# Latent attention with three gated layers: rotary additions, splits and output product later in a software pipeline

### What is the reference?

```python
def _layernorm(x, axis=-1, eps=1e-05):
    m = jnp.mean(x, axis=axis, keepdims=True)
    v = jnp.var(x, axis=axis, keepdims=True)
    return (x - m) / jnp.sqrt(v + eps)
...
    # _L0_attn_a_ref: B, S = 8, 256; 16 heads; D_NOPE, D_ROPE, D_V = 128, 64, 128
        q_latent = _layernorm(hidden_states @ q_a_w.T, q_a_ln_w, q_a_ln_b)
        q_nope = (q_latent @ q_b_w.T).reshape(B, S, N_HEADS, D_NOPE)
        q_rope = (q_latent @ q_rope_w.T).reshape(B, S, N_HEADS, D_ROPE)
        kv_mixed = hidden_states @ kv_a_w.T
        kv_latent, k_rope = (kv_mixed[..., :KV_LORA], kv_mixed[..., KV_LORA:])
        kv_latent = _layernorm(kv_latent, kv_a_ln_w, kv_a_ln_b)
        kv_dec = (kv_latent @ kv_b_w.T).reshape(B, S, N_HEADS, D_NOPE + D_V)
        k_nope, v = (kv_dec[..., :D_NOPE], kv_dec[..., D_NOPE:])
        k_rope = k_rope[:, :, None, :]
        q_rope = _apply_rope(q_rope, cos, sin)      # x * c + _rotate_half(x) * s
        k_rope = _apply_rope(k_rope, cos, sin)
        q = jnp.concatenate([q_nope, q_rope], axis=-1)
        k = jnp.concatenate([k_nope, jnp.broadcast_to(k_rope, (B, S, N_HEADS, D_ROPE))], axis=-1)
        scale = 1.0 / math.sqrt(D_NOPE + D_ROPE)
        scores = jnp.einsum('bqhd,bkhd->bhqk', q, k) * scale
        probs = jax.nn.softmax(scores, axis=-1)
        attn = jnp.einsum('bhqk,bkhd->bqhd', probs, v)
        attn = attn.reshape(B, S, N_HEADS * D_V)
        return attn @ o_w.T
...
    x = x + _L0_attn_a_ref(_layernorm(x, axis=-1), ...)
    x = x + _L0_ffn_ref(_layernorm(x, axis=-1), gate_cp, up_cp, down_cp)   # inner size 1024, spline weights
    x = x + _L0_attn_b_ref(_layernorm(x, axis=-1), ...)                    # gated product, inner size 512
    x = x + _L0_ffn_ref(_layernorm(x, axis=-1), gate_cp, up_cp, down_cp)
    return x
```

### Which lines change?

It moves calls in the engines' lists and removes or adds no work. `rope_sum` runs for step n + 3 instead of n + 4, `q_split` for n + 2 instead of n + 3, `q_rest` for n + 1 instead of n + 2. `us_split` stays in its step but goes to its end, `us_rest` goes to the front of the next step, and `output` comes two steps after where it was. In even steps `key_scores` stands in front of `values` on TensorE, and the exponentials in front of `u_copy` on ScalarE. On GpSimd `tap_sum` and `rope_sum` stand in front of the small operations and of `normalise`; on VectorE `residual` and `z_norm` come later; on the transfer queue `inverses_out` goes in front of `swap`.

```diff
--- before.py
+++ after.py
@@ -457,15 +457,15 @@
                     latents(t, 1, 1)
                 if s == 6 and b + 2 < NB:
                     latents(t, 2, 0)
-                if n % 2 == 0 and 0 <= n // 2 - 1 < GROUPS:
-                    values(n // 2 - 1)
                 if n < LAST:
                     key_scores(n, 0)
                     key_scores(n, 1)
+                if n % 2 == 0 and 0 <= n // 2 - 1 < GROUPS:
+                    values(n // 2 - 1)
                 if n == 3:
                     turn_k(t, 1)
-                if n % 2 == 1 and 0 <= (n - 5) // 2 < GROUPS - 2:
-                    output((n - 5) // 2)
+                if n % 2 == 1 and 0 <= (n - 7) // 2 < GROUPS - 3:
+                    output((n - 7) // 2)
                 if n == 1:
                     latents(t, 1, 0)
                 if n == 3:
@@ -477,6 +477,7 @@
                 if s == 7 and b + 2 < NB:
                     latents(t, 2, 1)
                 if n == LAST:
+                    output(GROUPS - 3)
                     turn_mx(Step(0, 0), 0)
                 for u in units_at(n):
                     turn_unit(u)
@@ -702,10 +703,8 @@
                     split_q(t, 1)
                 if 2 <= n <= PAIRS // 2 + 1:
                     output_weights(n - 2)
-                if n % 2 == 1 and 0 <= (n - 5) // 2 < GROUPS - 2:
-                    us_split((n - 5) // 2)
-                if n + 3 < LAST:
-                    q_split(n + 3)
+                if n + 2 < LAST:
+                    q_split(n + 2)
                 if s == 5 and b + 2 < NB:
                     split_x(t, 2)
                 if s == 2 and 1 <= b < NB - 1:
@@ -718,15 +717,17 @@
                     x_norm(t, 1)
                 if s == 2 and b >= 1 and b + 2 < NB:
                     x_norm(t, 2)
+                if n < LAST:
+                    exps(n, 0)
+                    exps(n, 1)
                 if n % 2 == 0 and s < TAPS and n < LAST:
                     tap_products(t, s)
                 if n % 2 == 0 and 0 <= n // 2 - 1 < GROUPS:
                     u_copy(n // 2 - 1)
-                if n < LAST:
-                    exps(n, 0)
-                    exps(n, 1)
                 if n % 2 == 1 and s < TAPS and n < LAST:
                     tap_products(t, s)
+                if n % 2 == 1 and 0 <= (n - 5) // 2 < GROUPS - 2:
+                    us_split((n - 5) // 2)
                 if n == 3:
                     split_k(t, 1)
                     x_norm(t, 2)
@@ -783,7 +784,7 @@
             query_weights(1, 1)
             for q in range(LEAD):
                 q_nope(t0, q, (Q, U, ST0, ST1)[q])
-            for n in range(3):
+            for n in range(2):
                 q_split(n)
             for n in range(LAST + 1):
                 step(n)
@@ -924,8 +925,10 @@
                 b, s = divmod(n, PAIRS)
                 t = Step(b, b)
                 more = b + 2 < NB
-                if s == 4 and b >= 1:
-                    residual(b - 1)
+                if n % 2 == 0 and 0 <= (n - 6) // 2 < GROUPS - 2:
+                    us_rest((n - 6) // 2)
+                if n + 1 < LAST:
+                    q_rest(n + 1)
                 if n == 1:
                     split_x(t, 1)
                 if n == 2:
@@ -934,12 +937,8 @@
                     maxima(n + 1, 0)
                 if n == 4:
                     split_q(t, 1)
-                if s == 0 and 1 <= b < NB - 1:
-                    z_norm(t, 1, 1)
                 if s == 5 and more:
                     split_x(t, 2)
-                if s == 7 and more:
-                    z_norm(t, 2, 0)
                 if n == 0:
                     x_stats(t, 1)
                     x_aggregate(t, 1, None)
@@ -956,16 +955,18 @@
                     values_weights()
                 if 2 <= n <= PAIRS // 2 + 1:
                     output_weights(n - 2)
-                if n % 2 == 1 and 0 <= (n - 5) // 2 < GROUPS - 2:
-                    us_rest((n - 5) // 2)
-                if 2 <= n + 2 < LAST:
-                    q_rest(n + 2)
                 if s == 2 and 1 <= b < NB - 1:
                     split_k(t, 1)
                 if n == 2:
                     z_stats(t, 1, 1)
                 if s == 3 and 1 <= b < NB - 1:
                     split_q(t, 1)
+                if s == 0 and 1 <= b < NB - 1:
+                    z_norm(t, 1, 1)
+                if s == 7 and more:
+                    z_norm(t, 2, 0)
+                if s == 6 and 1 <= b:
+                    residual(b - 1)
                 if n == 2:
                     z_norm(t, 1, 1)
                 if n == 3:
@@ -1115,7 +1116,6 @@
             q_rest(0)
             for i in range(TT):
                 maxima(0, i)
-            q_rest(1)
             dve.wait_ge(x1_loaded, 16)
             for n in range(LAST + 1):
                 step(n)
@@ -1206,6 +1206,10 @@
                 more = b + 2 < NB
                 if n == 0:
                     x_rsqrt(t, 1)
+                if 2 <= s <= TAPS and n < LAST:
+                    tap_sum(t, s - 1)
+                if n + 3 < LAST:
+                    rope_sum(t, s + 3)
                 if n == 2:
                     z_affine(t, 1, 0)
                     z_rsqrt(t, 1, 1)
@@ -1216,12 +1220,6 @@
                     z_affine(t, 2, 0)
                 if s == 0 and 1 <= b < NB - 1:
                     z_affine(t, 1, 1)
-                if 2 <= s <= TAPS and n < LAST:
-                    tap_sum(t, s - 1)
-                if n % 2 == 0 and 0 <= (n - 4) // 2 < GROUPS - 1:
-                    normalise((n - 4) // 2)
-                if n + LEAD < LAST:
-                    rope_sum(t, s + LEAD)
                 if n == 1:
                     z_rsqrt(t, 1, 0)
                 if n == 3:
@@ -1230,6 +1228,8 @@
                     z_rsqrt(t, 2, 0)
                 if s == 7 and more:
                     z_rsqrt(t, 2, 1)
+                if n % 2 == 0 and 0 <= (n - 4) // 2 < GROUPS - 1:
+                    normalise((n - 4) // 2)
                 if n == 0:
                     values_weights(2)
                 if n == LAST - PAIRS + 2:
@@ -1263,7 +1263,7 @@
             query_weights_rope(0)
             query_weights_rope(1)
             values_weights(0)
-            for q in range(LEAD):
+            for q in range(3):
                 rope_sum(t0, q)
             values_weights(1)
             for n in range(LAST + 2):
@@ -1357,10 +1357,10 @@
                 if n + 1 < LAST:
                     max_rows(n + 1, 0)
                     max_rows(n + 1, 1)
+                if n % 2 == 1 and 0 <= (n - 3) // 2 < GROUPS:
+                    inverses_out((n - 3) // 2)
                 if n + LEAD < LAST:
                     swap(n + LEAD)
-                if n % 2 == 1 and 0 <= (n - 3) // 2 < GROUPS:
-                    inverses_out((n - 3) // 2)
                 if n % 2 == 0 and 0 <= (n - 2) // 2 < GROUPS:
                     sums_in((n - 2) // 2)
                 if n % PAIRS == PAIRS - 1 and n < LAST:
```

### What does the profiler show before the change?

How to read it: one execution, slowest core, us unless ns; L and a number is a source line. 1 busy time by engine, 2 the same in 40 slices (tenths; PEclk the granted TensorE clock), 3 DMA queues, 4 the chain that set the end, 5 groups by cost and what they waited for, 6 DMA issues and landing times.

```text
span 854.6 us, 13090 instructions
## 1 busy us (share of the span) xinstructions
PE 762.8 (89%) x4412; PEld 632.7 (74%) x4412; DVE 504.3 (59%) x1000; ACT 384.3 (45%) x728; POOL 276.3 (32%) x252
## 2 busy tenths in 40 slices
PE   8886878888888889887988889999999999999997
PEld 7764665766676667666666678888878888888886
DVE  3675667566677776866868553453556565345333
ACT  2345548365466474755756542323313333232322
POOL 6645455455456555554647210000000000000000
PEclk9887989788899998999999999999999999999999
DMA  9610131311311313113231121000000000000000
GB/s 271 203 20 22 30 101 33 93 40 45 85 40 41 100 39 94 41 42 93 47 101 46 45 82 55 1 0 0 1 1 1 0 1 1 2 25 16 9 25 25
DMA packets 51370, 40.95 MB, mean 48 GB/s; under 512 B 32304, under 2 KB 40112, under 8 KB 51056
## 3 DMA queue, kind: packets, MB, share of 16 engines
q1 hardware_dynamic: 49472, 36.21, 15.9%
q10 hardware_dynamic: 1840, 4.00, 1.3%
HBM read 26.16 MB, written 2.23 MB: 33 GB/s over the span
## 4 chain that ended last, share of the span: by engine, by line
PE 64%; DVE 15%; DMA 6%; issue 6%; POOL 3%; SPq 3%; ACT 3%; DVEq 0%; ACTq 0%; POOLq 0%
PE ps L77 18%; PE ps L78 17%; PE ps L79 17%; DVE negmax L884 3%; DVE sinq L908 3%; DMA turned<-sinq 3%; PE ps L402 3%; DVE Qt L909 3%; DVE Us_lo L796 2%; PE ps L280 2%; PE ps L379 2%; POOL Qt L1152 2%; DMA ctrl_s<-in_ctrl 1%; DMA wqb_s<-in_wqb 1%; SPq L1322 1%
## 5 line engine op out<-in xcount | busy, mean ns | idle before, releaser
L1152 POOL TENSOR_TENSOR Qt<-Qt,turned 128x512 f32<-128x512 f32 x64 | 82.6, 1293 | 147.0 <-DMA turned<-sinq 108.2
L1036 DVE SCALAR_TENSOR_TENSOR htmp<-ps,silu 128x512 f32<-128x512 f32 x64 | 44.3, 692 | 144.9 <-PE ps L79 135.0
L884 DVE TENSOR_REDUCE negmax<-ps 128x2 fp32r<-128x512 f32 x128 | 84.5, 685 | 63.9 <-PE ps L379 63.5
L603 ACT ACTIVATE H_hi<-htmp 128x512 fp32r<-128x512 f32 x80 | 50.6, 632 | 126.8 <-DVE htmp L1036 126.8
L77 PE MATMUL ps<-Bo_hi,Us_hi 128*128 128x256 f32 x128 | 46.3, 362 | 65.0 <-DVE Us_lo L796 65.0
L1241 POOL TENSOR_TENSOR mrstd<-mvare,half 128x4 f32<-128x4 f32 x12 | 16.0, 1332 | 269.5 <-DVE mvare L1013 269.5
L755 ACT ACTIVATE silu<-ps 128x512 f32<-128x512 f32 x80 | 47.9, 598 | 110.4 <-PE ps L79 110.4
L77 PEld LDWEIGHTS ps<-Bo_hi,Us_hi 128*128 128x128 f32 x128 | 30.4, 238 | 78.1 <-DVE Us_lo L796 78.1
L603 ACT ACTIVATE QT_hi<-Qt 128x512 fp32r<-128x512 f32 x64 | 43.1, 674 | 96.0 <-POOL Qt L1152 95.4
L1201 POOL TENSOR_TENSOR rows_s<-rows_s,sprod 128x768 f32<-128x768 f32 x40 | 74.0, 1849 | 2.9 <-ACT sprod L603 2.9
L652 ACT ACTIVATE E<-ps 128x512 f32<-128x512 f32 x128 | 71.6, 591 | 6.5 <-PE ps L79 3.6
(11 more groups left out here) (168 smaller groups left out, 2139.4 us busy)
## 6 DMA issues: line engine op xcount, KB each, us to landing
turned<-sinq SPq DMA_DIRECT2D x128, 64.0 KB, 2.0
rB<-rdram SPq DMA_DIRECT2D x64, 128.0 KB, 2.9
basis_s<-in_basis SPq DMA_DIRECT2D x8, 768.0 KB, 4.8
Wn<-rows_s SPq DMA_DIRECT2D x8, 384.0 KB, 3.3
wo_s<-in_wo ACTq DMA_DIRECT2D x1, 2048.0 KB, 8.7
QT_hi<-negmax SPq DMA_DIRECT2D x128, 1.0 KB, 2.0
out_x<-X SPq DMA_DIRECT2D x4, 512.0 KB, 2.9
wqb_s<-in_wqb SPq DMA_DIRECT2D x2, 768.0 KB, 9.6
```

Of the source, the lines that this page charges most:

```text
L603: return act.activation(dst, src, ACT.Copy, **kw)
L884: dve.tensor_reduce(negmax[:, n % 2, i, :], S1[i].rearrange("p (j k) -> p j k", k=SEQ), AX.X, ALU.max, negate=True).then_inc(max_done, 1)
L1036: dve.scalar_tensor_tensor(htmp[:, j % 2, :], mUP[:, j % 2, :], scalar, silu[:, j % 2, :], ALU.mult, ALU.mult).then_inc(h_done, 1)
L1152: pool.tensor_tensor(dst, dst, turned[:, dq % LEAD, :, :], ALU.add).then_inc(qtok_done, 1)
```

### How long did it take before?

| | before |
|---|---|
| median of 3 runs | 848.28 us (847.81 to 852.87) |
| profiled execution, its own time | 856.43 us |
| its span | 854.6 us |
| mean granted clock of TensorE | 0.945 |
| TensorE busy | 762.8 us (89%) |
| VectorE busy | 504.3 us (59%) |
| ScalarE busy | 384.3 us (45%) |
| GpSimd busy | 276.3 us (32%) |

### What happened to the run time?

The kernel now needs 3.9% less time.

| | before | after |
|---|---|---|
| median | 849.68 us (847.81 to 852.87, 4 runs) | 817.22 us (812.44 to 819.70, 4 runs) |
| ratio to before | | 0.9607 (95% interval 0.9552 to 0.9663) |
| profiled execution, its own time | 856.43 us | 812.44 us |
| its span | 854.6 us | 810.6 us |
| mean granted clock | 0.945 | 0.971 |

A forecast was written before the change was run, and what follows sets the result against it. TensorE, with the most work of all engines in the attention steps, was taken as the bound, with its waits on the path. 848.3 - 61.4 (waits) + 16 (new waits) - 16 (clock) = 787 us, range 762 to 820.

The forecast's parts named there:

- That the wait goes: Attention steps: TensorE's 61.4 us of waits for the latents' low split, ahead of the output product, should nearly all go.
- The clock term: TensorE's attention work at the full granted clock: some 33 us less over 64 steps, half counted, 16 us.
- The term for new waits: VectorE waits for row sums ahead of the next rotary products: 0.5 us in each of 32 step pairs, 16 us.
- The reason given for the new waits: Product of probabilities and latents (1.87 us) runs behind key scores, its copy behind exponentials, so row sums reach VectorE later.
- The forecast's slow case: Late row sums hold up VectorE's query product and maxima 1.87 plus about 1 us per step pair: 92 us, near 879.

### Why the kernel became faster, and by about half of what was forecast

The kernel became 32.5 us faster because TensorE no longer waits for a split that came last on VectorE, and no more than that because VectorE and GpSimd now hold each other up: without the reads of GpSimd's tap additions the changed kernel took 773.9 us instead of 817.2.

**The cause of the gain.** TensorE stood 61.4 us for the low part of the split latents ahead of the output product, and it no longer does: 3.4 us are left. Delaying the output product and the latent splits alone took the kernel from 849.8 to 833.8 us (ratio 0.9808, interval 0.9738 to 0.9877). Delaying the rotary additions and splits alone gave 851.6 to 840.0 us (0.9885, 0.9807 to 0.9963), with the wait still at 62.3 us. The whole change gave 849.7 to 817.2 us (0.9607, 0.9552 to 0.9663).

**That the wait goes was right.** The forecast counted 61.4 us for it, and 58.0 us went (61.4 less 3.4).

**The clock term had about the right size in one pair of executions, and may be half of that.** The forecast gave 16 us for TensorE's work at a higher granted clock, as it no longer stands idle in every pair of steps. In the two profiled executions TensorE's busy time fell by 17.4 us (762.8 to 745.4) and the mean clock rose from 0.945 to 0.971. But the execution of before was a long one for its kernel. The kernel before with a memset in place of the tap additions took as long as the kernel before; its profiled execution of 847.2 us had a mean clock of 0.962 and 752.6 us of TensorE busy time, and beside that the fall is 7.2 us.

**The term for new waits was mis-sized.** The forecast took 16 us for them. But TensorE's time without work fell by 26.6 us only (91.8 to 65.2), while 58.0 us of one wait went: 31.4 us of new waits in the profiled executions, nearly twice as much. Most are waits for VectorE: 12.7 us for the query's rotary product, 10.9 us for the key split (2.8 before), 9.1 us for the key's rotary product. Another 8.7 us have no releaser in the profile. The sum of these terms is the 44.0 us between the two profiled executions (58.0 + 17.4 - 31.4); the medians, whose kernel before was faster than its profiled execution, lie 32.5 us apart. The forecast was 61 us of gain. The time lay inside the range of 762 to 820 us by 2.8 us, and that is owed to the width of the range: nothing in the forecast stood for what filled it.

**The reason given for the new waits was wrong.** The forecast put them on row sums that come later, as their product runs behind the key scores, and VectorE waits for them. That wait was 10.4 us before the change and 11.8 us after it. Putting the product back in front of the key scores, and its copy in front of the exponentials, gave 824.5 us instead of 817.2, so no gain.

**What took the rest is VectorE and GpSimd holding each other up.** The forecast counted every instruction at its old duration and had no term for this. ScalarE now makes the high split of the latents directly behind the tap products, so the tap addition on GpSimd and the low split on VectorE are released together. After the change 19 of the 32 low splits overlapped a tap addition and took 1.87 us in the mean, the other 13 took 0.68; before it, 2 overlapped one. The low split went from 717 to 1389 ns in the mean, the query's split from 846 to 1013 ns, GpSimd's rotary addition from 1294 to 1402 ns; VectorE's busy time rose from 504.3 to 532.0 us. With the tap additions replaced by a memset of 1760 ns, which reads nothing and leaves the sum out, the changed kernel took 773.9 us instead of 817.2, and the low split 689 ns. TensorE's waits for the query's rotary product, the key split and the key's rotary product fell by 21.6 us, from 32.7 to 11.1, and its whole time without work by 21.6 us too, from 65.2 to 43.6. The same replacement in the kernel before gave 849.0 us, ratio 0.9983: nothing. With the output product later alone it gave 833.3 instead of 833.8 us, but there 20 low splits still ran over 0.8 us, against 24 with the additions, since they met other GpSimd instructions. So the collisions that come with the tap additions cost the changed kernel 43 us, more than the 28.5 us by which the gain fell short of 61; the path without them had more to give than the forecast saw.

The memset is also 124 ns shorter than the tap addition's mean in the changed kernel, 5 us of GpSimd over 40 of them; beside the shortest addition, of 1.81 us, it is 50 ns shorter, 2 us over 40. That the reads and not those microseconds made the difference is argued: GpSimd stands idle far longer than that in these steps, and the low split fell by 700 ns in the mean. The Trainium skill says in the page "SBUF — State Buffer", section "Who interferes with whom", that a VectorE instruction with two SBUF inputs contends with a GpSimd instruction that reads SBUF and not with one that only writes it, and that the order of issue decides which of the two is blocked. The trace agrees: the split with two SBUF inputs, started 0.48 us behind an addition, took 1.92 us and ended 0.56 us after it, and beside the memset it took 0.69 us. An addition started 0.10 us behind a split took 2.30 us instead of 1.81, and the split 0.69. Products with an input in PSUM stayed at 0.69 us beside an addition.

**The forecast's slow case didn't come.** It had the row sums hold up VectorE by nearly 3 us in each pair of steps and the kernel end near 879 us. VectorE's whole wait for them was 11.8 us.

**What stays open.** Whether ScalarE's high split in front of its tap products would part the two releases, and keep the 43 us with all the work done, wasn't tried. How the gain between 833.3 and 773.9 us divides between the rotary chain, the order of the key scores and the other moves wasn't separated. The order of the key scores has a part by TensorE's waits for the exponentials: 15.4 us with the output product later alone, 10.1 us in the changed kernel with the old order of the key scores, none in the changed kernel. Delaying the rotary chain alone brought collisions as well (VectorE busy 518.6 us instead of 504.3); what it would give without them wasn't measured.

### What carries over to other kernels?

When a wait of the busiest engine is taken away, look at the next one in line: here VectorE went from 69 to 81 to 90 per cent busy, and most of its delays then reached TensorE (when 30.7 us of its busy time went, TensorE stood 21.6 us less). When a call is moved in one engine's list, look at what it now releases at the same moment as its neighbour: a VectorE instruction with two SBUF inputs and a GpSimd instruction that reads SBUF, released together by ScalarE, cost more here than half of what the moved waits had cost. A low mean in the groups of the kernel before (717 ns) holds for the order before; an instruction with two SBUF inputs should be costed for its new place, by its duration beside a GpSimd instruction, which the trace of before already had (a query split beside one took some 1.3 us, a free one 0.69).

### What did the hardware show that wasn't expected?

The cost of a collision isn't over with the instruction that met it. In the changed kernel VectorE and GpSimd took turns. A tap addition started at 220.67 us and took 1.84 us, where the shortest took 1.81. Behind it the low split of the latents took 1.92 us instead of 0.69, GpSimd's rotary addition 1.73 instead of 1.29, and the query's low split 1.77 instead of 0.69: three instructions in a row ran long. So 30.7 us of VectorE's busy time were 43 us of kernel time. In the profiled executions TensorE stood 21.6 us less when the reads were gone (65.2 to 43.6 us) and its busy time fell by 16.0 us (745.4 to 729.4) at a mean granted clock of 0.988 instead of 0.971, which makes the 37.6 us between the two spans (810.6 and 773.0).
